# A graph-propagation and LayerNorm kernel: TensorE's order tables laid out anew, the load of x and the store moved within a step

## The diff under test

The tables "second", "middle" and "last" order TensorE's items anew. At the end of a step the order a0 g30 s0 a1 g31 s1 becomes a0 a1 g30 g31 s0 s1 in "middle" (a0 a1 g30 s0 g31 s1 in "second"), and y0 comes before t0. The load of x moves from ahead of the last load of a step (index 15 of 16) to ahead of index 7. The store is issued by SyncE ahead of load index 4 of step b, for batch b-3, in place of by ScalarE in step b for batch b-2. The set DOUBLED names the same three units as the number did.

```diff
--- before.py
+++ after.py
@@ -47,7 +47,7 @@
 
 
 UNITS = [(2, 2), (1, 1), (3, 3), (0, 1), (2, 3), (0, 2), (1, 3), (0, 3), (1, 2), (0, 0)]
-DOUBLED = 3
+DOUBLED = {(1, 1), (2, 2), (3, 3)}
 
 
 
@@ -88,7 +88,7 @@
         a_at[I, J, k] = at
         at += width
         for parity in range(2):
-            if parity == 1 and u >= DOUBLED:
+            if parity == 1 and (I, J) not in DOUBLED:
                 s_at[1, I, J, k] = s_at[0, I, J, k]
             else:
                 s_at[parity, I, J, k] = end
@@ -257,7 +257,7 @@
 
 MEAN_AT, VARIANCE_AT = 4, 7
 RESIDUAL_AT, CENTRE_AT, NORMALISE_AT = 5, 9, 16
-SQUARE_AT, ROOT_AT, STORE_AT = 8, 11, 15
+SQUARE_AT, ROOT_AT = 8, 11
 
 END_TILED = [g for g, (_, tiles) in enumerate(END_GROUPS) if tiles]
 END_PLACE = {g: i % 2 if i < 4 else (i - 4) % 3 for i, g in enumerate(END_TILED)}
@@ -278,7 +278,7 @@
     return before[-1] if before else None
 
 
-X_LOAD_AT = LOAD_OF[0, 0]
+X_LOAD_AT, STORE_LOAD_AT = min(LOAD_OF[UNITS[5]], LOAD_OF[UNITS[5][::-1]]), LOAD_OF[UNITS[3]]
 ROWS_LAG = 8
 
 END_PAIR = 0
@@ -291,16 +291,16 @@
     "first": """
         m0 m1 m2 m3 m4 m5 m6 m7 m8 m9 m10 m11 m12 m13 m14 m15 m16 m17 m18 m19 a0 a1 s0 s1""",
     "second": """
-        m2 t0 g0 g1 m3 m4 t1 g2 m5 t2 g3 m6 m7 t3 g4 g5 t4 m8 g6 g7 t5 g8 m9 t6 g9 m10 g10 g11 m11 t7 g12 g13
-        m12 t8 g14 m13 t9 g15 g16 g17 m14 t10 g18 g19 m15 t11 g20 m16 t12 g21 g22 m17 t13 g23 g24 g25 m18 t14
-        g26 m19 t15 g27 g28 g29 a0 g30 s0 a1 g31 s1""",
+        m2 t0 t1 g0 m3 m4 t2 g1 m5 g2 m6 m7 t3 g3 g4 m8 t4 g5 g6 m9 t5 g7 g8 g9 t6 m10 g10 m11 t7 g11 g12 g13
+        m12 t8 g14 m13 t9 g15 g16 g17 m14 t10 g18 m15 t11 g19 g20 g21 m16 t12 g22 m17 t13 g23 g24 g25 m18 t14
+        g26 m19 t15 g27 g28 g29 a0 a1 g30 s0 g31 s1""",
     "middle": """
-        m2 t0 y0 t1 g0 m3 t2 m4 g1 m5 g2 m6 t3 g3 g4 m7 t4 g5 g6 m8 t5 g7 g8 g9 m9 t6 g10 g11 t7 m10 g12 g13 t8
-        m11 g14 g15 m12 t9 g16 g17 m13 t10 g18 m14 t11 g19 g20 m15 t12 g21 m16 g22 g23 m17 t13 g24 g25 m18 t14
-        g26 m19 t15 g27 g28 g29 a0 g30 s0 a1 g31 s1""",
+        m2 y0 t0 t1 g0 m3 t2 m4 g1 m5 g2 m6 t3 g3 m7 g4 g5 t4 m8 g6 g7 t5 m9 g8 g9 t6 g10 m10 t7 g11 m11 g12 g13
+        t8 m12 g14 m13 t9 g15 g16 g17 t10 m14 g18 m15 t11 g19 g20 g21 m16 t12 g22 m17 t13 g23 g24 g25 m18 t14
+        g26 m19 t15 g27 g28 g29 a0 a1 g30 g31 s0 s1""",
     "last": """
-        m2 t0 y0 t1 g0 m3 t2 m4 g1 m5 g2 m6 t3 g3 g4 m7 t4 g5 g6 m8 t5 g7 g8 g9 m9 t6 g10 g11 t7 m10 g12 g13 t8
-        m11 g14 g15 m12 t9 g16 g17 m13 t10 g18 m14 t11 g19 g20 m15 t12 g21 m16 g22 g23 m17 t13 g24 g25 m18 t14
+        m2 y0 t0 t1 g0 m3 t2 m4 g1 m5 g2 m6 t3 g3 m7 g4 g5 t4 m8 g6 g7 t5 m9 g8 g9 t6 g10 m10 t7 g11 m11 g12 g13
+        t8 m12 g14 m13 t9 g15 g16 g17 t10 m14 g18 m15 t11 g19 g20 g21 m16 t12 g22 m17 t13 g23 g24 g25 m18 t14
         g26 m19 t15 g27 g28 g29 g30 g31""",
     "end": """
         t0 t1 s0 t2 s1 t3 t4 y0 g0 g1 g2 g3 t5 t6 t7 g4 g5 g6 g7 g8 g9 t8 t9 t10 g10 g11 g12 g13 g14 g15 t11 t14 t15
@@ -539,6 +539,10 @@
                 sp.dma_start(x_in[parity][:, :, :], node_rows(x[bass.ds(b, 1), :, :]))\
                     .then_inc(x_landed[parity], 16)
 
+            def store(q):
+                sp.wait_ge(normed, q + 1)
+                sp.dma_start(node_rows(out[bass.ds(q, 1), :, :]), res[:, :, :]).then_inc(out_stored, 16)
+
             def step(b, parity):
                 if not has(b, 0):
                     return
@@ -546,22 +550,18 @@
                     before = (m - W_SLOTS) % NL
                     batch_before = b if m >= W_SLOTS else b - 1
                     _, _, unit_before, mirror_before = LOADS[before]
+                    if m == STORE_LOAD_AT and has(b, 3):
+                        store(b - 3)
+                    if m == X_LOAD_AT and has(b, 1):
+                        if has(b, 2):
+                            sp.wait_ge(x_added, b - 1)
+                        load_x(b, parity)
                     for h in range(2):
-
-
-
                         if has(batch_before, 0):
                             if mirror_before:
                                 sp.wait_ge(mirrored, batch_before * NP + 2 * unit_before + 2)
                             else:
                                 sp.wait_ge(summed, batch_before * NC + KB * unit_before + 2 * h + 2)
-                        if m == X_LOAD_AT and h == 0 and has(b, 1):
-
-
-
-                            if has(b, 2):
-                                sp.wait_ge(x_added, b - 1)
-                            load_x(b, parity)
                         first = row * SB + h * 2 * P
                         sp.dma_start(w_ring[:, m % W_SLOTS, 2 * h:2 * h + 2, :],
                                      node_rows(adj[bass.ds(b, 1), first:first + 2 * P, col * SB:(col + 1) * SB]))\
@@ -570,6 +570,7 @@
                     load_x(b, parity)
 
             all_steps(step)
+            store(B - 3)
             sp.wait_ge(end_normed, 2)
             first = KB * 3
             sp.dma_start(node_rows(out[bass.ds(B - 1, 1), first * P:(first + KB) * P, :]),
@@ -683,7 +684,7 @@
                 if k == 0:
 
 
-                    read = b - (1 if u >= DOUBLED else 2)
+                    read = b - (2 if (I, J) in DOUBLED else 1)
                     if due(count := read * NB + UNIT_DONE[I, J]):
                         dve.wait_ge(s_turned, count)
                         dve.wait_ge(naturals_used, read * NC + NATURAL_DONE[I, J])
@@ -988,8 +989,6 @@
                                 squares_of(q)
                             if n == ROOT_AT and has(b, 2):
                                 root_variance(q)
-                            if n == STORE_AT and has(b, 2):
-                                store(q)
                     if has(b, 1) and (kind == "t" or (kind, item) == ("s", 0)):
                         multiplied = [ring_before("pair", m) for what, m in order[:i] if what == "m"]
                         ready = max((n + 1 for what, n, earlier in multiplied if what == "pair" and not earlier), default=0)
```

## What the kernel has to compute

```python
# x: (8, 2048, 64), adj: (8, 2048, 2048), U: (2048, 16), w_scale: scalar, all float32
def _L0_gnn_ref(x, W, U, w_scale):
    Ws = 0.5 * (W + jnp.swapaxes(W, -1, -2))
    A = jax.nn.sigmoid(U @ U.T)
    K = Ws * A[None, :, :]
    deg = jnp.maximum(K.sum(axis=-1), EPS)
    d = jax.lax.rsqrt(deg)
    K = K * d[:, :, None] * d[:, None, :]
    return w_scale * jnp.einsum('bnm,bmc->bnc', K, x)

def reference(x, adj, U, w_scale):
    x = x + _L0_gnn_ref(x, adj, U, w_scale)
    return (x - mean(x)) / sqrt(var(x) + 1e-5)      # over the last axis
```

## Baseline

| | before |
|---|---|
| median of 3 runs | 528.16 us (526.02 to 535.95) |
| profiled execution, own time | 532.02 us |
| profiled execution, span | 530.2 us |
| TensorE matmul busy | 456.5 us (86%) |
| VectorE busy | 409.9 us (77%) |
| ScalarE busy | 345.5 us (65%) |
| GpSimd busy | 338.3 us (64%) |
| TensorE idle before mirror transposes, ended by a DMA of w_ring | 34.2 us |
| chain that ended last | PE 55%, DMA 24%, ACT 6%, DVE 6%, issue 5%, SPq 4% |
| load of a ring half slot, issue to landing | 7.4 us median |
| store of res, issue to landing | 14.7 us median |
| a1 and g31 at the step's end (244.94, 245.27 and 245.71 us) | 0.40 and 0.87 us of TensorE |
| a store's issue in that step | 270.59 us |

### Its profile

One profiled execution on the slowest core, in us unless ns is written; L12 is line 12 of the kernel. 1 busy time (PEld: TensorE's weight loads), 2 busy tenths in 40 slices (PEclk: granted clock), 3 DMA queues, 4 the chain that ended last, 5 costly groups with the idle time before them and its releaser, 6 DMA issues.

```text
span 530.2 us, 14922 instructions
## 1 busy us (share of the span) xinstructions
PE 456.5 (86%) x5680; PEld 242.9 (46%) x5680; DVE 409.9 (77%) x772; ACT 345.5 (65%) x965; POOL 338.3 (64%) x323
## 2 busy tenths in 40 slices
PE   4777689999998799979998899979998899989992
PEld 3434345455454454445454454445444454445540
DVE  4697769778998399878997699869997599854533
ACT  3587748766777558757776757865876567866321
POOL 1288727874788457993878657884699457972110
PEclk9999999999999799999999999999999899989997
DMA  8899978989699968999699968998799968950020
GB/s 266 267 333 380 279 264 292 364 275 351 222 327 329 328 203 267 354 299 373 209 319 322 366 239 273 381 320 299 260 325 330 336 200 284 384 136 1 2 60 21
DMA packets 104983, 143.71 MB, mean 271 GB/s; under 512 B 39376, under 2 KB 39376, under 8 KB 104912
## 3 DMA queue, kind: packets, MB, share of 16 engines
q1 hardware_dynamic: 88736, 138.69, 76.8%
q10 hardware_dynamic: 16176, 4.06, 3.4%
HBM read 138.54 MB, written 4.19 MB: 269 GB/s over the span
## 4 chain that ended last, share of the span: by engine, by line
PE 55%; DMA 24%; ACT 6%; DVE 6%; issue 5%; SPq 4%; DVEq 0%; ACTq 0%
PE y L1142 25%; DMA w_ring<-in_adj_dram 24%; PE mirror L1061 10%; PE y L1156 8%; PE turned L1115 6%; SPq L566 4%; DVE mirror L675 2%; ACT summed_row L876 2%; ACT back L902 1%; PE turned L1074 1%; PE y L1029 1%; ACT y_t L908 1%; DVE x_scaled L719 1%; PE mirror L1134 1%; ACT a_store L883 1%
## 5 line engine op out<-in xcount | busy, mean ns | idle before, releaser
L644 POOL TENSOR_TENSOR colacc<-colacc,s_store 128x512 f32<-128x512 f32 (+2 forms) x232 | 265.3, 1144 | 58.5 <-DVE s_store L691 30.2
L675 DVE TENSOR_TENSOR mirror<-mirror,w_ring 128x512 f32<-128x512 f32 (+1 forms) x320 | 180.9, 611 | 61.0 <-PE mirror L1061 39.7
L1142 PE MATMUL y<-s_store,x_scaled 128*64 128x512 f32 (+3 forms) x640 | 203.9, 559 | 4.1 <-DVE x_scaled L719 4.0
L691 DVE TENSOR_TENSOR s_store<-mirror,a_store 128x512 f32<-128x512 f32 (+1 forms) x320 | 179.2, 602 | 21.6 <-PE y L1142 20.2
L902 ACT ACTIVATE back<-turned 128x512 f32<-128x512 f32 x210 | 116.9, 595 | 111.0 <-PE turned L1115 72.0
L876 ACT ACTIVATE summed_row<-s_store 128x512 uint8<-128x512 f32 (+1 forms) x320 | 176.9, 564 | 0.0
L1156 PE MATMUL y<-back,x_scaled 128*64 128x512 f32 (+3 forms) x504 | 162.3, 535 | 0.0
L1061 PEld LDWEIGHTS mirror<-ident,w_ring 64*128 64x128 f32 x2176 | 89.9, 150 | 144.9 <-issue 62.9
L1061 PE MATMUL mirror<-ident,w_ring 64*128 64x64 f32 x2176 | 114.4, 243 | 38.7 <-DMA w_ring<-in_adj_dram 34.2
L1115 PE MATMUL turned<-ident,s_store 64*128 64x64 f32 x1680 | 74.5, 228 | 12.4 <-ACT back L902 12.4
L1142 PEld LDWEIGHTS y<-s_store,x_scaled 128*64 128x64 f32 x640 | 54.8, 140 | 62.8 <-issue 49.0
(11 more groups left out here) (73 smaller groups left out, 212.3 us busy)
## 6 DMA issues: line engine op xcount, KB each, us to landing
w_ring<-in_adj_dram SPq DMA_DIRECT2D x256, 512.0 KB, 7.4
x_in<-in_x_dram SPq DMA_DIRECT2D x8, 512.0 KB, 6.7
out_dram<-res ACTq DMA_DIRECT2D x7, 512.0 KB, 15.1
out_dram<-w_ring ACTq DMA_DIRECT2D x3, 128.0 KB, 2.6
res<-in_L_gnn_U_dram SPq DMA_DIRECT2D x1, 128.0 KB, 4.1
out_dram<-w_ring SPq DMA_DIRECT2D x1, 128.0 KB, 2.3
w_col<-in_L_gnn_w_scale_dram ACTq DMA_DIRECT2D x1, 0.5 KB, 3.3
```

Source lines behind the costliest of these rows:

```text
L644: pool.tensor_tensor(acc, acc, chunk, ALU.add).then_inc(cols_added, 1)
L675: dve.tensor_tensor(chunk, chunk, row_halves(w_blocks(m, k, col0 // P, KB)), ALU.add).then_inc(summed, 1)
L691: dve.tensor_tensor(row_halves(s_store[:, at:at + width]), mirrored_chunk(parity, c), row_halves(a_store[:, a0:a0 + width]), ALU.mult).the ...
L1142: pe.matmul(y[lane(J), J % 2, P * block0:SB], x_scaled[:, KB * I + k, :], s_store[:, at:at + SB - P * block0], start=first[J] == ("natural ...
```

## Forecast, written ahead of the run

TensorE was taken as busiest, with gaps from adjacency block loads where the DMA is saturated. From 528.2 us, 21 us for moved transfers came off and 9 us for later column sums were added: 516 us, range 503 to 532.

## Measured

Run time went down by 3.4%.

The changed kernel took 510.25 us in the median of 4 runs (507.69 to 512.38), beside 529.46 us for the kernel before (526.02 to 535.95): a ratio of 0.966, 95% interval 0.958 to 0.974. That is faster, by about 18 us. The ratio is of fast runs alone: 535.95 us of the kernel before was a slow one, and its profiled execution (532.02 us, span 530.2 us) lies about 4 us above its fast runs, too. The profiled execution of the changed kernel took 512.38 us, and its span is 510.5 us.

The account below looks back on a forecast made before the run.

Parts of the forecast that it names:

- The size of one load: DMA engines: an x load was estimated at 2.6 us, the same as each of the seven stores.
- The credit: Saturated end of a step: moving store and x load frees up to 5.2 us; 3.5 us credited per step, 21 in all.
- half of the relief: Saturated stretch of a step: the store's move takes 2.6 us of the up to 5.2 us per step out of it.
- The charge of 9 us for the new end of a step: Column sums wait for a1 and g31, so x_scaled and first product come some 1.3 us later, seven times.
- The reshuffled middle moves the same products; I count nothing: Middle of the order tables: the same products are moved, so no gain or loss was counted.
- The feared wait: Scaling of y waits for the store: VectorE stands about 6 us in six steps, kernel 548 us; chance of slower 0.12.

## Looking back

### Why the prediction was right, and which of its terms were not

**The main cause: the load of x stood ahead of the last block of a step, in a full DMA queue, and TensorE waited for that block.** The forecast was 516 us (503 to 532) from 528.2, by moving transfers out of the stretch in which TensorE waits for blocks of the matrix; measured were 510.25 us, ratio 0.966 (0.958 to 0.974). The mechanism holds. Moving the load of x alone gave 511.11 us (ratio 0.967). Leaving the load where it was and shrinking it to a sixteenth gave 508.95 us (ratio 0.961), so what counted was the transfer at that place, 3.1 us of all DMA engines per load by the queue's busy time. TensorE's waits for blocks fell from 34.2 us to 17.9 and 19.8 us in these two kernels, and to 18.6 us in the whole change.

**What was not foreseen: part of the gain is TensorE's clock.** In the profiled execution of the kernel before, three of five steps ran at the full clock and took 58.25 us on average, beside 56.1 us after: 2.2 us each, less than the 3.1 us of the load. The other two took 61.9 and 60.7 us. In them TensorE stood 2.96 and 2.57 us at a stretch for a block, and behind that its granted clock was 0.50 for some microseconds. Of the 19.7 us between the two spans 7.9 us are busy time of the same 5680 matmul pieces, 3.8 us of it in these two steps; the rest is idle time. The kernels with the x load moved or shrunk still had one such step each, outside their five, the kernel before three in all: the mean granted clock of their runs was 0.987 to 0.995, and 0.970 to 0.984 before. The clock is a share of the gain and not a rival for it, as the steps at the full clock are shorter as well. The forecast had only the waiting.

**The size of one load: 2.6 us estimated from the stores, 3.1 us measured.** Small and harmless. An x load has 256-byte rows where a block of the matrix has 2 KB rows: 0.5 MB of x took 3.1 us, while 138.69 MB in the load queue took 407.2 us, 1.5 us per 0.5 MB. The Trainium skill, "DMA: Bandwidth & Descriptors", section Specifications, asks for 512 bytes or more for line rate. The trace agrees in direction.

**The credit: 21 us for both moves, 18 us measured for the whole.** The credit was cut from 31 us because TensorE had only about 4 us idle per step in that stretch. That cap was the right thought for the waiting, but 21 us was 4 us too much for the moves: with both transfers moved and the old tables the kernel took 511.4 us (ratio 0.970), a gain of 17 us by medians, and a part of that is the clock's.

**The store: half of the relief was credited to it, and it gave nothing on top.** Both moved gave 0.970, x alone 0.967. In the kernel before, the store was issued at 270.59 and took 14.7 us in the median to land; TensorE was busy for 14.00 us of the 14 up to 279, and waited 1.23 us for a block at 281.7. The x load was issued at 285.36, just ahead of the last block, and TensorE stood 2.2 us for that block at 294 and 295 us. The DMA engines were full in both places; where TensorE had work left, the store's transfer could hide. Whether the store's move alone would have gained something with x left in place was not tried.

**The charge of 9 us for the new end of a step was wrong; none of it shows in the time.** The step that failed: because the column sums come after a1 and g31 (a first transpose of the next batch and half a group of products, 1.27 us), x_scaled and the first product were said to come 1.3 us later, and each step to be longer by that, seven times. With the old end put back in the changed kernel the time was 511.22 us (ratio 0.966, the same), where 9 us less was due; its steps took 55.7 us, beside 56.1 with the new end. The delay itself is there: the first product comes 5.61 us behind the start of the sums with the new end and 5.91 us with the old, so counted from the same items it is about 1 us later (1.27 + 5.61 - 5.91). But TensorE did not wait for x_scaled: in both kernels, which share the new middle (y0 ahead of t0), it stood 1.18 us for ScalarE's copy of stored blocks just ahead of that product. With the old tables it had waited 4.0 us in all for x_scaled; the new end was not tried with the old middle. What shows as the price of the new end is 0.78 us of waiting for the copy of the sums, 5.1 us in seven steps instead of 1.2. The length of the step hardly changed, 0.4 us at the most; where the rest of it makes up for the later product is not shown.

**"The reshuffled middle moves the same products; I count nothing" was right only next to the moved load.** The new tables alone gave 519.44 us, ratio 0.982 (0.976 to 0.988), some 9 us, by shortening the same waits for blocks (34.2 to 21.1 us). Three of its five steps ran at the full clock and took 56.4 us on average, nearly as short as with the whole change; two still had a wait of 3.66 and 2.74 us at a stretch, a clock of 0.50 behind it, and took 61.9 and 61.2 us. Added to the moved transfers they gave nothing that can be told from noise. The parts do not add up: 17 and 9 us apart, 18 us together. After both of them what is left is mainly TensorE's own work, 51.8 us in a step of 55.9 us, and its waits for ScalarE's copies. That this is now the floor was shown only in part: with x shrunk to a sixteenth in the changed kernel the steps fell only from 56.1 to 55.4 us. The errors in the sum, 9 us too much charged and 3 to 4 us too much credited, point opposite ways and leave the forecast 6 us above the measured time. That it came so near is in part luck.

**The feared wait did not come.** The way to slower was that the scaling of y would wait for a store issued about 8 us before it, taking 14.7 us as it used to. The 548 us given for it do not follow from its own terms: 528.2, less half of 21, plus 9, plus six times 6 us is 563 us. The store was issued 8.9 us ahead and landed in 6.8 us (median), and VectorE did not wait.

### What to carry to other kernels

Place a transfer that is not urgent where the DMA share is low, or at least where no engine is waiting for the block behind it. Here a load that stood in one queue ahead of the block needed next, worth 3.1 us of the DMA engines, cost 2.2 to 2.4 us in an ordinary step and more in the steps in which the wait grew long and the clock fell; at its new place it costs at most 0.7 us. Size such a transfer from the busy time of its queue (3.1 us here), not from issue to landing (6.7 us here). When busy time of unchanged work differs between two profiles, look at the granted clock step by step before calling the whole gain waiting. When two remedies act on the same wait, do not add their gains: here 17 and 9 us gave 18 us together. And when an item is moved ahead of a chain, compare the length of whole steps before charging its delay: here the first product came about 1 us later and the step was 0.4 us longer at the most.

### What was not expected of the hardware

The same store of 512 KB landed in 14.7 us in the median when issued from ScalarE's queue in mid-step, and in 6.8 us from SyncE's queue at a step's start; the last store, from ScalarE's queue with no loads left, took 3.8 us. The Trainium skill, "DMA: Bandwidth & Descriptors", section Queues, rings and completion order, says that an engine takes turns between queues packet by packet. With 256-byte rows against 2 KB rows that would let the store advance slowly beside the loads. That the queue matters more than the place is also what the load of x suggests: of the same size and with the same rows, from SyncE's queue in the fullest stretch of a step, it landed in 6.7 us in the median. But it goes the other way, and no run here moves the store's place or its queue alone, so this stays an explanation that was only argued.
